# Score pass of a relational graph layer: right rows added onto the left rows by the gather itself

**Profiler page.** One profiled execution on the slowest core, in us unless ns is written; L12 is line 12 of the kernel. 1 busy time (PEld: TensorE's weight loads), 2 busy tenths in 40 slices (PEclk: granted clock), 3 DMA queues, 4 the chain that ended last, 5 costly groups with the idle time before them and its releaser, 6 DMA issues. The chain is left out here.

```text
span 8463.7 us, 92918 instructions
## 1 busy us (share of the span) xinstructions
PE 4948.2 (58%) x23667; PEld 3194.3 (38%) x23667; DVE 5194.2 (61%) x19201; ACT 1854.6 (22%) x4679; POOL 5665.5 (67%) x5712
## 2 busy tenths in 40 slices
PE   3444433433333333389898998898788888444443
PEld 3333322333323333244233333333277777433332
DVE  4333363544454444676888888888888887533335
ACT  0000022222212222210223232323255544300000
POOL 7777607777737777410777777777767777377774
PEclk8555566666666666699999999999899999655555
DMA  2111112222223222177787888888767777111111
GB/s 73 52 51 52 46 26 75 76 81 81 73 55 83 78 76 77 43 300 317 247 251 245 251 250 248 243 246 244 210 189 211 211 212 208 30 51 52 51 51 43
DMA packets 433870, 1155.53 MB, mean 137 GB/s; under 512 B 105716, under 2 KB 147156, under 8 KB 420424
## 3 DMA queue, kind: packets, MB, share of 16 engines
q0 software_dynamic: 295984, 849.83, 35.0%
q1 hardware_dynamic: 122892, 275.14, 9.5%
q10 hardware_dynamic: 14476, 24.62, 0.9%
HBM read 1016.65 MB, written 132.52 MB: 136 GB/s over the span
## 5 line engine op out<-in xcount | busy, mean ns | idle before, releaser
L817 POOL DMA_INDIRECT gat_ring<-gat_table,psrc_idx x1664 | 1631.7, 981 | 839.2 <-issue 487.3
L568 DVE TENSOR_TENSOR acc<-acc,bank 128x129 f32 (+1 forms) x1664 | 480.9, 289 | 1253.0 <-PE bank L539 1208.2
L1743 POOL DMA_INDIRECT pair<-right_table,idx_r_idx x782 | 784.6, 1003 | 357.4 <-issue 210.9
L1894 POOL DMA_INDIRECT msg<-left_table,pidx_idx x832 | 807.7, 971 | 281.3 <-issue 231.6
L1743 POOL DMA_INDIRECT acc<-left_table,idx_l_idx x782 | 796.4, 1018 | 238.4 <-issue 211.2
L514 POOL DMA_INDIRECT gcn_sum_ring<-gcn_table,src_idx x782 | 769.1, 983 | 276.2 <-issue 238.0
L514 POOL DMA_INDIRECT gin_sum_ring<-in_x,src_idx x782 | 770.0, 985 | 251.0 <-issue 237.1
L1782 PE MATMUL bank<-pair,ident 128*128 128x512 f32 x1564 | 834.7, 616 | 71.4 <-DMA pair<-right_table,idx_r_idx 71.0
L1805 ACT ACTIVATE positive<-acc 128x512 f32<-128x512 f32 x782 | 492.4, 630 | 1574.0 <-DVE acc L1833 1573.9
L539 PE MATMUL bank<-gcn_sum_ring,gcn_sum_hot 128*128 x1664 | 420.4, 433 | 616.1 <-DMA gcn_sum_ring<-gcn_table,src_idx 590.7
L539 PE MATMUL bank<-gin_sum_ring,gin_sum_hot 128*128 x1664 | 403.0, 418 | 558.0 <-DMA gin_sum_ring<-in_x,src_idx 520.4
(11 more groups left out here) (539 smaller groups left out, 9180.0 us busy)
## 6 DMA issues: line engine op xcount, KB each, us to landing
gat_place<-local_rows SPq DMA_DIRECT2D x128, 416.0 KB, 3.9
left_table<-rel_out SPq DMA_DIRECT2D x49, 1032.0 KB, 4.9
right_table<-rel_out SPq DMA_DIRECT2D x49, 1032.0 KB, 3.9
feat<-attr_rows SPq DMA_DIRECT2D x194, 256.0 KB, 5.8
gat_ring<-gat_table,psrc_idx POOLq DMA_INDIRECT x1664
types<-type_rows SPq DMA_DIRECT2D x98, 256.0 KB, 4.5
msg<-left_table,pidx_idx POOLq DMA_INDIRECT x832
gin_sum_ring<-in_x,src_idx POOLq DMA_INDIRECT x782, 2.5
```

The source lines that it names most:

```text
L817: e.indirect_dma_start(ring[:, at:at + TROW], None, table[:, :], bass.IndirectOffsetOnAxis(ap=ed["psrc"][:, i:i + 1], axis=0)).then_inc(*g ...
L1743: e.indirect_dma_start(to[j % NG][:, n * LROW:(n + 1) * LROW], None, tab[:, :], bass.IndirectOffsetOnAxis(ap=idx[:, i:i + 1], axis=0)).the ...
L1894: e.indirect_dma_start(rows[j % NG][:, n * LROW:(n + 1) * LROW], None, left[:, :], bass.IndirectOffsetOnAxis(ap=ed["pidx"][:, i:i + 1], ax ...
```

**Starting point.**

| what | value |
|---|---|
| median time | 8465.83 us |
| profiled execution, span of its trace | 8465.56 us, 8463.7 us |
| busy: GpSimd, VectorE, TensorE, ScalarE | 5665.5, 5194.2, 4948.2, 1854.6 us |
| right gathers (line 1743) | 782, 784.6 us, mean 1003 ns |
| left gathers (line 1743) | 782, 796.4 us, mean 1018 ns |
| identity products (line 1782) | 1564 passes, 834.7 us, mean 616 ns |
| feature products (line 1779) | 2346, 660.9 us, mean 392 ns |
| relu on ScalarE (line 1805) | 782, 492.4 us, mean 630 ns |
| adding the bank to the left rows (line 1833) | 782, 531.8 us, mean 680 ns |

**Task.**

```
x = LN(x + gnn0(x)); x = LN(x + gnn1(x)); x = LN(x + relational(x)); x = LN(x + gcn(x))

# relational layer, N = 6250 nodes, E = 100000 edges, R = 4 types, H = 4 heads, HC = 512
xl = einsum('nf,rfh->nrh', h, W_l) + b_l
xr = einsum('nf,rfh->nrh', h, W_r) + b_r
xl_e = xl[src, edge_type]                       # left rows
xr_e = xr[dst, edge_type]                       # right rows
e_feat = edge_attr @ W_e[type, :De] + rel_emb[type] @ W_e[type, De:]
x = leaky_relu(xl_e + xr_e + e_feat, 0.2).reshape(E, H, C)
score = einsum('ehc,ehc->eh', x, att[edge_type])
alpha = softmax of score over the edges of one (dst, type)
agg = segment_sum(xl_e * alpha) ; ...           # then mean, gate, FFN, layer norms
```

**Patch.** The left rows are gathered plainly into one set of ten pair buffers. Three pairs of tiles later GpSimd waits until that pair's left rows have landed, and gathers the right rows into the same buffer with an add. TensorE no longer multiplies the right rows by the identity; its third feature product ends the sum in the bank. VectorE waits for the right rows alone, and copies the four linear values instead of adding two sets of them.

```diff
--- before.py
+++ after.py
@@ -1710,12 +1710,11 @@
     edge_w, attp, gate = t["edge_w"], t["attp"], t["gate"]
     with ExitStack() as mid:
         sb = lambda n, cols, dt=F32, rows=P: k.sb(n, cols, dt, rows, mid)
-        NG, NA, NX, NE, NF, AHEAD = 6, 3, 3, 3, 3, 1
+        NG, LATER, NA, NX, NE, NF, AHEAD = 10, 3, 3, 3, 3, 3, 1
         W = BATCH * P
         spare = NB * ROW // (PAIR * LROW)
         pairs = [acc[:, j * PAIR * LROW:(j + 1) * PAIR * LROW] for j in range(spare)]
-        pairs += [sb(f"pair{j}", PAIR * LROW)[:, :] for j in range(2 * NG - spare)]
-        lefts, rights = pairs[0:NG], pairs[NG:2 * NG]
+        pairs += [sb(f"pair{j}", PAIR * LROW)[:, :] for j in range(NG - spare)]
         feats = [sb(f"feat{j}", 2 * W, BF16) for j in range(NF)]
         types = [sb(f"types{j}", W, BF16) for j in range(NF)]
         positive = [sb(f"positive{j}", HC) for j in range(NA)]
@@ -1727,22 +1726,31 @@
             "masked", "edge_made", "summed", "relued", "scored", "lin_added")
         soft.begin()
         soft.scored, soft.lin_added = scored, lin_added
-        side = lambda buf, i: buf[(i // PAIR) % NG][:, (i % PAIR) * LROW:(i % PAIR) * LROW + HC]
-        tail = lambda buf, j: buf[j % NG].rearrange("p (n f) -> p n f", f=LROW)[:, :, HC:LROW]
+        side = lambda i: pairs[(i // PAIR) % NG][:, (i % PAIR) * LROW:(i % PAIR) * LROW + HC]
+        tail = lambda j: pairs[j % NG].rearrange("p (n f) -> p n f", f=LROW)[:, :, HC:LROW]
         place = lambda i: divmod(i + FRONT, SPAN)
         with k.nc.Block() as block:
             @block.gpsimd
             def _(e):
-                for i in range(TILES):
-                    j, n = divmod(i, PAIR)
-                    for tab, idx, to, got, used in ((right, ed["idx_r"], rights, right_in, edge_made),
-                                                    (left, ed["idx_l"], lefts, left_in, relued)):
-                        if n == 0 and j >= NG:
-                            e.wait_ge(*used.at((j - NG + 1) * PAIR))
+                def rows_of(tab, idx, j, got, op):
+                    for n in range(PAIR):
+                        i = j * PAIR + n
+                        e.indirect_dma_start(
+                            pairs[j % NG][:, n * LROW:(n + 1) * LROW], None, tab[:, :],
+                            bass.IndirectOffsetOnAxis(ap=idx[:, i:i + 1], axis=0), compute_op=op
+                        ).then_inc(*got[j % NG].up(16))
+
+
+                for j in range(TILES // PAIR + LATER):
+                    if j < TILES // PAIR:
+                        if j >= NG:
+                            e.wait_ge(*relued.at((j - NG + 1) * PAIR))
                             e.wait_ge(*lin_added.at(j - NG + 1))
-                        e.indirect_dma_start(
-                            to[j % NG][:, n * LROW:(n + 1) * LROW], None, tab[:, :],
-                            bass.IndirectOffsetOnAxis(ap=idx[:, i:i + 1], axis=0)).then_inc(*got[j % NG].up(16))
+                        rows_of(left, ed["idx_l"], j, left_in, ALU.bypass)
+                    r = j - LATER
+                    if r >= 0:
+                        e.wait_ge(*left_in[r % NG].at(PAIR * (r // NG + 1), 16))
+                        rows_of(right, ed["idx_r"], r, right_in, ALU.add)
 
             @block.sync
             def _(e):
@@ -1776,10 +1784,8 @@
                     x = k.psum[bank_x[i % NX]][:, 0:HC]
                     for q, half in enumerate((0, 0, 1)):
                         m = feats[j % NF][:, half * W + n * P:half * W + (n + 1) * P]
-                        e.matmul(x, m, edge_w[:, q * LROW:q * LROW + HC], start=(q == 0), stop=False)
-                    if i % PAIR == 0:
-                        e.wait_ge(*right_in[(i // PAIR) % NG].at(PAIR * (i // PAIR // NG + 1), 16))
-                    e.matmul(x, c["ident"][:, :], side(rights, i), start=False, stop=True).then_inc(*edge_made.up())
+                        m = e.matmul(x, m, edge_w[:, q * LROW:q * LROW + HC], start=(q == 0), stop=(q == 2))
+                    m.then_inc(*edge_made.up())
                     if i >= NE:
                         e.wait_ge(*scored.at(i - NE + 1))
                     e.matmul(k.psum[bank_a[i % NE]][:, 0:HC], types[j % NF][0:3 * R, n * P:(n + 1) * P], attp[:, :],
@@ -1802,7 +1808,7 @@
                     e.wait_ge(*summed.at(i + 1))
                     if i >= NA:
                         e.wait_ge(*scored.at(i - NA + 1))
-                    e.activation(positive[i % NA][:, :], side(lefts, i), ACT.Relu, scale=0.8).then_inc(*relued.up())
+                    e.activation(positive[i % NA][:, :], side(i), ACT.Relu, scale=0.8).then_inc(*relued.up())
                     cn, n = place(i)
                     if cn:
                         soft.chunk_scalar(e, cn - 1, n)
@@ -1823,12 +1829,10 @@
                             soft.prepare_vector(e, edge_w, gate)
                         if i % BATCH == 0 and i + BATCH < TILES:
                             mask(i // BATCH + 1)
-                        j, xs = i // PAIR, side(lefts, i)
+                        j, xs = i // PAIR, side(i)
                         if i % PAIR == 0:
-                            e.wait_ge(*left_in[j % NG].at(PAIR * (j // NG + 1), 16))
                             e.wait_ge(*right_in[j % NG].at(PAIR * (j // NG + 1), 16))
-                            e.tensor_tensor(soft.straight_of(cn, n), tail(lefts, j), tail(rights, j), ALU.add
-                                            ).then_inc(*lin_added.up())
+                            e.tensor_copy(soft.straight_of(cn, n), tail(j)).then_inc(*lin_added.up())
                         e.wait_ge(*edge_made.at(i + 1))
                         e.tensor_tensor(xs, xs, k.psum[bank_x[i % NX]][:, 0:HC], ALU.add).then_inc(*summed.up())
                         if cn and n:
```

**Outcome.** The kernel now needs 6.6% more time.

The kernel takes 9025.21 us (median of 8 runs, 9021.82 to 9036.62) against 8465.98 us before (8 runs): a ratio of 1.0662, 95% interval 1.065 to 1.0673, so 6.6% or 559 us slower. The forecast was 8750 us in a range of 8390 to 8980 us: the direction held, the time did not. The traced execution took 9045.42 us, with a span of 9043.6 us.

A forecast was written before the change was run, and what follows sets the result against it. The prediction took the DMA engines to become the bound: at 2.98 to 3.05 us a tile, 782 x (0.35 to 0.42) adds 270 to 330 us to the score pass. It forecast 8750 us, range 8390 to 8980 us.

The forecast's parts named there:

- GpSimd sets the pace before the change: Score pass: a tile's two gathers cost GpSimd at least 2.51 us of 2.63 us seen; TensorE and VectorE follow closely.
- The DMA engines become the bound at 2.98 us a tile: Score pass: a second read doubles the right gather; 0.86 + 1.72 + 0.40 = 2.98 us of DMA, adding 270 to 330 us.
- GpSimd may also need longer: Right gathers in the score pass: GpSimd may take longer to write descriptors for an add; no size given.
- Up to 94 us to be gained if an adding gather cost no more than a plain one: Score pass: gain ends at GpSimd's 2.51 us a tile, 782 x 0.12 = 94 us; chance of faster by over 0.2% 0.30.
- Taking the identity product off TensorE takes TensorE off the path: Score pass: removes two TensorE passes of about 0.6 us per tile and its wait for right rows.
- Ten buffers with the add three pairs later, seven pairs of lead, are enough: Gather buffers in the score pass: ten shared buffers, add three pairs later, leave seven pairs of lead, enough; no time given.

**Why the prediction was right in direction and too low in size.**

**The main cause.** An indirect gather that adds takes GpSimd 1640 ns in the mean, where a plain one takes 1003 ns, and GpSimd was already full in the score pass. With two gathers to a tile and an issue gap of 0.305 us ahead of each, it needed 1.00 + 1.02 + 0.61 = 2.63 us before, which is the tile's whole time, and needs 1.06 + 1.64 + 0.61 = 3.31 us after. Over 782 tiles the pass grew by 528 us, of the 580 us between the two traced executions (559 us between the medians). On a second chip, where the kernel before took 8488.3 us, the kernel with the right rows gathered plainly and all else of the change in place took 8494.5 us, and the kernel before with the add alone put onto it 9051.84 us.

**GpSimd sets the pace before the change: right.** It was the starting point of the forecast. The forecast then let the DMA engines take over, but GpSimd kept the pace: after the change it had 326.58 us of work plus 73.8 us of issue gaps in 400 us.

**The DMA engines become the bound at 2.98 us a tile: wrong, and this is the step that failed.** The size of the DMA work was forecast well: an adding gather was put at 1.72 us of the 16 engines and took 1.65, where a plain one takes 0.86, and 0.88 of 3.31 us is 2.91 us of DMA work a tile against 2.98. The Trainium skill, Collectives: The Full Stack, section The bandwidth ceiling: the fold count and why AG ≠ RS ≠ AR, says of a reduction between cores that an add in the DMA engines needs two source reads for one write, which halves the rate against a copy (by 1.93 as measured there). This trace agrees in size, with 1.65 / 0.86 = 1.9 for a gather. But the DMA engines did not set the pace; GpSimd did, at 3.31 us a tile. With right rows of a quarter of the bytes, still added, the DMA share fell from 0.88 to 0.60, and the pass took 2581 us where it took 2587 with full rows.

**"GpSimd may also need longer": named, and left out of the sum.** This clause named what came, an adding gather that costs GpSimd more, but the sum put it at nothing and gave no reason, though the forecast itself called GpSimd the engine that sets the pace. Every 0.1 us more for each right gather costs 78 us there, and the 0.64 us that came cost 498. The sum, on the DMA engines alone, went up to 330 us, some 8796 us; the range's upper end of 8980 us has no sum of its own, and the result lies 45 us above it. The plain left gathers also grew, from 1018 to 1060 ns, 33 us in all. That the kernel would be slower came out right, but through another engine than the one in the sum: the direction was partly luck.

**Up to 94 us to be gained if an adding gather cost no more than a plain one: wrong.** That price took the median of a gather, 953 ns, for GpSimd's floor. The mean is 1003 ns for the right and 1018 ns for the left gathers, and with the issue gaps GpSimd had no idle time left. With plain right gathers and without the identity product the time was that of before (a ratio of 1.0009).

**Taking the identity product off TensorE takes TensorE off the path: right, and worth nothing.** Its busy time fell from 357 to 270 us in 400 us. In the kernel with plain right gathers it fell to 301 us, and that kernel gained nothing from it.

**Ten buffers with the add three pairs later, seven pairs of lead, are enough: right.** The new wait for the left rows ended none of GpSimd's waits, and the wait for a free buffer ended only 41 of the gaps before 1564 gathers, 12.5 us in all.

**What to carry to other kernels.**

Before moving an addition into a gather, look at who issues it: if GpSimd is full (busy time plus issue gaps fill the stretch), the add has to be priced in GpSimd's time per gather, and here that price was the same with a quarter of the bytes. Take the mean, not the median, when summing a full engine's time, and put a number on each cost that falls on the engine that sets the pace, even if only as a bound. Removing work from an engine that isn't the bound, here 835 us of TensorE, bought nothing.

**What the runs showed of the hardware that was not expected.**

- An adding gather of 128 rows takes GpSimd 0.64 us more than a plain one (1640 against 1003 ns), with rows of 2064 and of 516 bytes alike (618 and 617 ns more in the median). The add also shows as more packets in the queue: 64 more for each right gather with full rows (346032 - 295984 = 50048 = 782 x 64 over the whole execution) and 112 more with quarter rows (346032 - 258448 = 87584 = 782 x 112). GpSimd's extra time is the same in both, so it does not follow the number of added packets. What GpSimd does in that time the traces don't show.
- Plain gathers of an earlier layer, before any adding gather of the same execution, were slower too in the kernels with adding gathers. Their mean was 981 ns before, 983 and 986 ns in the two kernels with plain right gathers, but 1010 ns in the changed kernel and 1038 and 1036 ns in the kernel with added quarter rows and the kernel before with the add alone; the medians were 944, 944 and 947 against 952, 955 and 955 ns. Over 1664 gathers that is 1681.1 against 1631.7 us in the changed kernel; it accounts for most of the 57 us by which the score pass starts later. Each figure is from one traced execution, and those of one kernel can differ by as much: the kernel with added quarter rows took 9047 and 9049 us in two executions and 9098 us in two others, one of them the traced one. Why is open; no run was made for it.
- TensorE's granted clock fell from 0.97 to 0.63 in a stretch of 400 us in the score pass, a mean between its two levels of 1.2 and 2.4 GHz, while its busy time fell from 357 to 270 us. The feature products went from 392 to 550 ns in the mean of the execution. With plain right gathers the clock stood at 0.73, and that kernel was as fast as before. In the changed kernel VectorE waited for TensorE for only 7.2 us from 4200 to 5800 us, so the lower clock did not set the pace there either.
